# Sums of squares moved to GpSimd in float32, and VectorE's scale sums moved to PSUM, in an eight-core transformer block

## The diff under test

- `square_sum` on TensorE is gone. GpSimd adds each half's squares (bfloat16, 128x512) to a float32 row in SBUF (`add_squares`, two per pair); the row shares its place with `Tr`. Silu of the same half in the next pair now waits for this addition (`gs`) instead of the matmul.
- After the last pair, two float32 matmuls with ones (`onesf`) add the row over partitions.
- In `sum_pair` the running sum of 1024 columns lies in PSUM, banks 6 and 7. It is taken down to 512 columns (`Tu`, SBUF) while the second unit is added, so there are six instructions instead of five. One of them now stands in front of the first half's `gate`. The first two pairs keep the old way (`reduce_pair`).
- `RS` and `sc` have one buffer each instead of two.

```diff
--- before.py
+++ after.py
@@ -152,9 +152,10 @@
     Mm = at("Mm", 8, F32)
     Lt = at("Lt", 24, F32)
     Rc = at("Rc", 24, F32)
-    RS = [at("RS_%d" % i, 256, F32) for i in range(2)]
-    sc = [at("sc_%d" % i, 256, BF16) for i in range(2)]
+    RS = at("RS", 256, F32)
+    sc = at("sc", 256, BF16)
     Tr = at("Tr", 1024, F32)
+    gsum = at("gsum", 1024, F32, o=cur[0] - 4096)
     X0 = (cur[0] + 63) // 64 * 64
     H0 = X0 + 32768
     R0 = H0 + 131072
@@ -194,6 +195,8 @@
     As = [at("As_%d" % i, 2048, BF16, o=R0 + o * KB)
           for i, o in enumerate((4, 28))]
     ss_ = [at("ss_%d" % i, 512, BF16, o=R0 + (40 + i) * KB) for i in range(2)]
+    Tu = at("Tu", 512, F32, o=R0 + 46 * KB)
+    onesf = at("onesf", 128, F32, o=R0 + 42 * KB)
     E0 = R0 + 44 * KB
     mask = at("mask_sb", 256, BF16, o=E0)
     idb = at("idb_sb", 128, BF16, o=E0 + 512)
@@ -434,18 +437,40 @@
             for db in range(14, 16):
                 load_wo(db)
             load_pair(3)
+            def add_squares(j, hf):
+                n = 2 * j + hf
+                g = gsum[:, hf * 512:hf * 512 + 512]
+                e.wait_ge(S["sqr"], n + 1)
+                if j == 0:
+                    e.tensor_copy(g, ss_[hf][:, :]).then_inc(S["gs"], 1)
+                else:
+                    e.wait_ge(S["gs"], n - 1)
+                    e.tensor_tensor(g, g, ss_[hf][:, :], AL.add
+                                    ).then_inc(S["gs"], 1)
+
             for j in range(4, NPAIR):
+                add_squares(j - 4, 0)
                 e.wait_ge(S["gu_mm"], 2 * (j - 4) + 2)
                 load_pair(j)
+                add_squares(j - 4, 1)
+            for j in range(NPAIR - 4, NPAIR - 2):
+                add_squares(j, 0)
+                add_squares(j, 1)
+            e.wait_ge(S["af"], unit_of_pair(62, 1) + 1)
+            e.memset(onesf[:, :], 1.0).then_inc(S["gw"], 1)
             e.wait_ge(S["gu_mm"], 2 * 62)
             e.wait_ge(pq_st[0], 32)
             e.wait_ge(pq_st[1], 16)
             e.dma_start(out=WP[0][:, :], in_=wpq[0, :, :]
                         ).then_inc(wp_ld[0], 16)
+            for hf in range(2):
+                add_squares(NPAIR - 2, hf)
+            add_squares(NPAIR - 1, 0)
             e.wait_ge(S["gu_mm"], 2 * NPAIR)
             for t in (1, 2):
                 e.dma_start(out=WP[t][:, :], in_=wpq[t, :, :]
                             ).then_inc(wp_ld[t], 16)
+            add_squares(NPAIR - 1, 1)
             for t in range(NPQ, 16):
                 for x in range(4):
                     e.wait_ge(S["p_mm"], 4 * (t - 3) + x + 1)
@@ -606,7 +631,7 @@
                 n = 2 * j + hf
                 e.wait_ge(S["gu_mm"], n + 1)
                 if n >= 2:
-                    e.wait_ge(S["sum_mm"], n - 1)
+                    e.wait_ge(S["gs"], n - 1)
                 e.activation(ss_[hf][:, :], bank(gb(hf)), AF.Silu
                              ).then_inc(S["si"], 1)
 
@@ -629,7 +654,7 @@
                 if j < NPAIR:
                     silu(j, 0)
                     square(j, 0)
-            e.wait_ge(S["sum_mm"], 2 * NPAIR)
+            e.wait_ge(S["sum_mm"], 2)
             e.activation(inv[:, :], PS[:, 3072:4096], AF.Sqrt,
                          scale=1.0 / FFH, bias=eps_rms[:, 0:1]
                          ).then_inc(S["inv_a"], 1)
@@ -698,7 +723,7 @@
 
             def scale_view(u):
                 _a, _w, _c, g, f, b, _n = s_unit(u)
-                return sc[b][:, 0:f].unsqueeze(1).broadcast_to([128, g, f])
+                return sc[:, 0:f].unsqueeze(1).broadcast_to([128, g, f])
 
             def over(u):
                 a, f, n = s_unit(u)[0], s_unit(u)[4], s_unit(u)[6]
@@ -749,44 +774,67 @@
                 e.tensor_tensor(Tr[:, 0:256], Tr[:, 0:256], Tr[:, 256:512],
                                 AL.add).then_inc(S["tr"], 1)
                 e.wait_ge(S["tr"], n + 5)
-                e.tensor_tensor(RS[b][:, 0:128], Tr[:, 0:128], Tr[:, 128:256],
+                e.tensor_tensor(RS[:, 0:128], Tr[:, 0:128], Tr[:, 128:256],
                                 AL.add).then_inc(S["rp"], 1)
                 e.wait_ge(S["rp"], t + 1)
-                e.tensor_scalar(sc[b][:, 0:128], RS[b][:, 0:128], 1.0 / 128,
+                e.tensor_scalar(sc[:, 0:128], RS[:, 0:128], 1.0 / 128,
                                 1e-8, AL.mult, AL.max).then_inc(S["scl"], 1)
 
-            def sum_pair(j, step):
+            def reduce_pair(j):
 
                 u = unit_of_pair(j, 0)
                 a, c = s_unit(u)[0], s_unit(u + 1)[0]
                 n = 5 * NPQ + 4 * j
+                e.wait_ge(S["ab"], u + 1)
+                e.tensor_tensor(Tr[:, :], a[:, 0:1024], a[:, 1024:2048],
+                                AL.add).then_inc(S["tr"], 1)
+                e.wait_ge(S["ab"], u + 2)
+                for x in range(2):
+                    e.wait_ge(S["tr"], n + 1 + x)
+                    e.tensor_tensor(Tr[:, :], Tr[:, :],
+                                    c[:, x * 1024:x * 1024 + 1024], AL.add
+                                    ).then_inc(S["tr"], 1)
+                e.wait_ge(S["tr"], n + 3)
+                e.tensor_tensor(Tr[:, 0:512], Tr[:, 0:512], Tr[:, 512:1024],
+                                AL.add).then_inc(S["tr"], 1)
+                if j >= 1:
+                    e.wait_ge(S["ss"], j)
+                e.wait_ge(S["tr"], n + 4)
+                e.tensor_tensor(RS[:, :], Tr[:, 0:256], Tr[:, 256:512],
+                                AL.add).then_inc(S["rs"], 1)
+
+            def sum_pair(j, step):
+
+                u = unit_of_pair(j, 0)
+                a, c = s_unit(u)[0], s_unit(u + 1)[0]
+                n = 5 * NPQ + 4 * NPO + 5 * (j - NPO)
+                Tp = PS[:, 3072:4096]
                 if step == 0:
                     e.wait_ge(S["ab"], u + 1)
-                    e.tensor_tensor(Tr[:, :], a[:, 0:1024], a[:, 1024:2048],
+                    e.tensor_tensor(Tp, a[:, 0:1024], a[:, 1024:2048],
                                     AL.add).then_inc(S["tr"], 1)
-                elif step < 3:
-                    if step == 1:
-                        e.wait_ge(S["ab"], u + 2)
-                    e.wait_ge(S["tr"], n + step)
-                    e.tensor_tensor(Tr[:, :], Tr[:, :],
-                                    c[:, (step - 1) * 1024:step * 1024],
+                elif step == 1:
+                    e.wait_ge(S["ab"], u + 2)
+                    e.wait_ge(S["tr"], n + 1)
+                    e.tensor_tensor(Tp, Tp, c[:, 0:1024], AL.add
+                                    ).then_inc(S["tr"], 1)
+                elif step == 2:
+                    e.wait_ge(S["tr"], n + 2)
+                    e.tensor_tensor(Tu[:, :], Tp[:, 0:512], c[:, 1024:1536],
                                     AL.add).then_inc(S["tr"], 1)
                 elif step == 3:
                     e.wait_ge(S["tr"], n + 3)
-                    e.tensor_tensor(Tr[:, 0:512], Tr[:, 0:512],
-                                    Tr[:, 512:1024], AL.add
-                                    ).then_inc(S["tr"], 1)
+                    e.tensor_tensor(Tu[:, :], Tu[:, :], Tp[:, 512:1024],
+                                    AL.add).then_inc(S["tr"], 1)
+                elif step == 4:
+                    e.wait_ge(S["tr"], n + 4)
+                    e.tensor_tensor(Tu[:, :], Tu[:, :], c[:, 1536:2048],
+                                    AL.add).then_inc(S["tr"], 1)
                 else:
-                    if j >= 2:
-                        e.wait_ge(S["ss"], j - 1)
-                    e.wait_ge(S["tr"], n + 4)
-                    e.tensor_tensor(RS[j % 2][:, :], Tr[:, 0:256],
-                                    Tr[:, 256:512], AL.add
-                                    ).then_inc(S["rs"], 1)
-
-            def reduce_pair(j):
-                for step in range(5):
-                    sum_pair(j, step)
+                    e.wait_ge(S["ss"], j)
+                    e.wait_ge(S["tr"], n + 5)
+                    e.tensor_tensor(RS[:, :], Tu[:, 0:256], Tu[:, 256:512],
+                                    AL.add).then_inc(S["rs"], 1)
 
             def quantise_pair(j):
                 u = unit_of_pair(j, 0)
@@ -927,16 +975,18 @@
                     sum_pair(j + 2, 2)
                 if q:
                     scaled(u + 1)
+                if s:
+                    sum_pair(j + 2, 3)
                 if j < NPAIR:
                     gate(j, 0)
                 if q:
                     signed(u)
                 if s:
-                    sum_pair(j + 2, 3)
+                    sum_pair(j + 2, 4)
                 if q:
                     signed(u + 1)
                 if s:
-                    sum_pair(j + 2, 4)
+                    sum_pair(j + 2, 5)
             e.wait_ge(S["inv_a"], 1)
             e.reciprocal(inv[:, :], inv[:, :]).then_inc(S["inv_v"], 1)
             e.wait_ge(S["inv_v"], 1)
@@ -1140,7 +1191,7 @@
                 e.wait_ge(S["rs"], j + 1)
```

(21 more changed lines are left out.)

## The program it belongs to

```python
xn = _layernorm(x)                      # x: (4, 2048, 2048) float32
x = x + attention(xn) + ffn(xn)         # 16 heads of 128, causal

def ffn(x):                             # H = 8192
    gu = x @ ternary_quant(w_gate_up).T # w_gate_up: (2 * 8192, 2048)
    gate, up = jnp.split(gu, 2, axis=-1)
    h = silu(gate) * up
    hn = h * rsqrt(mean(h * h, axis=-1) + eps)
    return hn @ ternary_quant(w_proj).T # w_proj: (2048, 8192)

def ternary_quant(w):                   # groups of 64 neighbours in a row
    scale = clip(mean(abs(w)), 1e-8)    # per group, w in bfloat16
    return clip(round(w / scale), -1, 1) * scale
```

## The kernel as it stood

| what | value |
|---|---|
| time, three runs | 2294.47, 2514.57 (median), 2718.94 us |
| profiled execution, its own time | 2290.93 us |
| its span, slowest core (core 5) | 2289.4 us |
| spans of the 8 cores | 2275.5 to 2289.4 us |
| granted TensorE clock, 8 cores | 0.987 to 0.992 |
| PE (TensorE matmul) busy | 2210.5 us, 97% of the span |
| DVE (VectorE) busy | 1690.0 us, 74% |
| ACT (ScalarE) busy | 1011.9 us, 44% |
| POOL (GpSimd) busy | 94.4 us, 4% |
| chain that ended last | PE 90%, of it 39% on L1208 (`gate_up`), 1% on L1219 (`square_sum`) and 1% on L1143 (`scale_sum`) |
| DVE busy in the gate/up stage, 1200 to 1600 us | 351.14 of 400 us, with PE busy in all of it |

### Profiler output for the unedited kernel

The page is one execution under the profiler, slowest core; times in us unless marked ns, Lnnn a source line. Parts: engine busy times, 40 slices in busy tenths (PEclk is TensorE's granted clock), DMA queues, the critical chain, the costliest instruction groups (busy, mean ns, idle before and its releaser), DMA issues.

```text
span 2289.4 us, 31371 instructions; the slowest of 8 cores (2275.5 to 2289.4 us)
## 1 busy us (share of the span) xinstructions
PE 2210.5 (97%) x10432; PEld 1024.6 (45%) x10432; DVE 1690.0 (74%) x2342; ACT 1011.9 (44%) x1222; POOL 94.4 (4%) x182
## 2 busy tenths in 40 slices
PE   5999999899998799999999999999999999999999
PEld 2544444444444244444444444444444444444444
DVE  5556775665656625888888888888888738989982
ACT  4665554454554423444444333444444225555540
POOL 0000000000000000000000000000000000000000
PEclk9999999999999899999999999999999999999999
DMA  8974565655657695444443343444444255566541
GB/s 227 206 139 113 88 97 84 105 93 84 116 91 103 130 224 173 74 74 74 74 72 69 68 71 72 74 74 74 74 74 72 58 154 114 111 113 118 111 83 46
DMA packets 192637, 232.96 MB, mean 102 GB/s; under 512 B 158688, under 2 KB 158944, under 8 KB 181088
## 3 DMA queue, kind: packets, MB, share of 16 engines
q0 software_dynamic: 25632, 136.33, 34.9%
q1 hardware_dynamic: 164256, 76.80, 14.5%
q10 hardware_dynamic: 2592, 17.83, 2.3%
HBM read 300.12 MB, written 23.07 MB: 141 GB/s over the span
## 4 chain that ended last, share of the span: by engine, by line
PE 90%; DVE 3%; DMA 3%; issue 2%; ACT 1%; DVEq 0%; SPq 0%; POOL 0%; ACTq 0%; POOLq 0%
PE PS L1208 39%; PE PS L1240 19%; PE PS L1066 12%; PE PS L1167 7%; PE PS L1132 5%; PE PS L1123 3%; PE PS L1098 2%; DMA Wv_sb<-Wv 1%; DMA PTA<-P 1%; PE PS L1143 1%; PE PS L1219 1%; DVE st L672 1%; DVE Mn L870 1%; DMA xf<-x_kv 1%; PE PS L1059 1%
## 5 line engine op out<-in xcount | busy, mean ns | idle before, releaser
L1208 PE MATMUL PS<-XT,W 128*128 128x512 bf16 x4096 | 914.9, 379 | 0.0
L1208 PEld LDWEIGHTS PS<-XT,W 128*128 128x128 bf16 x4096 | 400.8, 98 | 477.6
L1240 PE MATMUL PS<-Hb,WP 128*128 128x512 bf16 x2048 | 442.2, 379 | 0.0
L1240 PEld LDWEIGHTS PS<-Hb,WP 128*128 128x128 bf16 x2048 | 200.3, 98 | 241.5
L563 ACT ACTIVATE P<-PS,Mn 128x1024 bf16<-128x1024 f32 (+1 forms) x192 | 172.9, 900 | 197.6 <-DVE Mn L870 188.1
L610 ACT ACTIVATE ss<-PS 128x512 bf16<-128x512 f32 x128 | 76.4, 597 | 405.4 <-PE PS L1208 405.4
L482 ACT ACTIVATE A<-W 128x2048 bf16<-128x2048 bf16 x128 | 243.0, 1901 | 0.0
L870 DVE TENSOR_REDUCE Mn<-PS 128x1 f32<-128x1024 f32 (+1 forms) x192 | 183.9, 958 | 74.3 <-PE PS L1098 60.5
L1066 PE MATMUL PS<-XT,Wk 128*128 128x512 bf16 x1024 | 232.5, 381 | 0.0
L707 DVE TENSOR_TENSOR A<-A,sc 128x2048 bf16<-128x2048 bf16 x180 | 219.7, 1222 | 13.6 <-DVE sc L802 11.4
L714 DVE TENSOR_TENSOR A<-A,sc 128x2048 bf16<-128x2048 bf16 x180 | 219.2, 1219 | 0.4
(11 more groups left out here) (97 smaller groups left out, 1835.6 us busy)
## 6 DMA issues: line engine op xcount, KB each, us to landing
W<-wgu POOLq DMA_DIRECT2D x64, 1024.0 KB, 8.1
WP<-wp POOLq DMA_DIRECT2D x52, 512.0 KB, 5.1
xf<-x_kv ACTq DMA_DIRECT2D x16, 1024.0 KB, 7.4
Wv_sb<-Wv POOLq DMA_DIRECT2D x16, 512.0 KB, 13.6
Wk<-Wk POOLq DMA_DIRECT2D x16, 512.0 KB, 6.6
accd<-ast SPq DMA_DIRECT2D x16, 512.0 KB, 4.3
acc<-accd SPq DMA_DIRECT2D x16, 512.0 KB, 5.2
out<-ost SPq DMA_DIRECT2D x15, 512.0 KB, 3.7
```

The source lines that it names most:

```text
L1208: ii = e.matmul(bank(gb(hf) + gu), w[:, k * 256 + gu * 128:k * 256 + gu * 128 + 128], XT4[:, 0, k, hf * 512:hf * 512 + 512], start=(k == 0 ...
L1240: return e.matmul(bank(pb(db) + hf), WP[db % 3][:, c * 128:(c + 1) * 128], Hb[:, c * TQ + hf * 512:c * TQ + hf * 512 + 512], start=(c == 0 ...
```

## A guess before measuring

TensorE was taken to set the pace, with VectorE next: 2291 - 28 for removed matmuls + 3 at the end = 2266 us, raised to 2272 for small losses in some pairs, range 2259 to 2350.

## Timing with the edit

Change in run time: +2.4%.

The changed kernel takes 2352.4 us (median of four runs), 1.0245 times the time before, with a 95% interval of 1.0225 to 1.0265. The forecast was 2272 us, with a range of 2259 to 2350. Comparisons and times from here on leave out runs in which a whole die ran slower; what remains is 2348.7, 2350.6 and 2354.2 us for the changed kernel and 2294.3 and 2294.5 for the one before.

The account below looks back on a forecast made before the run.

Parts of the forecast that it names:

- all but undisturbed: Gate/up stage: 2266 us if VectorE isn't disturbed by GpSimd; a small loss in some pairs was likely, so 2272.
- the full collision: Gate/up pairs: each GpSimd addition holds VectorE up for its whole length, 2.8 us a pair; about one chance in five.
- the strongest way to slower: Gate/up pairs: GpSimd additions block VectorE, 2.1 us a pair beyond its room over 62 pairs, thus about 2396 us.
- 1.4 us per addition: GpSimd's addition of 512 columns: guessed at twice VectorE's 0.69 us for 512 float32 columns, as no row prices it.
- the 0.7 of room: Gate/up pair: VectorE's slack before TensorE needs the weights, 1.2 us before the change, shrinking to about 0.7 us.
- the forecast's own sum: Slower case: 2.8 us a pair held up, less 0.7 of room, over 62 pairs on top of 2266 us.
- The gain: TensorE in the gate/up stage: 128 matmuls with ones removed, 0.22 us each, together 28 us.
- The hand-over to the last projection: After the last pair: GpSimd's last addition, about 1.4 us, then two float32 matmuls, 1.7 us; 3 us added.
- The extra sum instruction, the row in PSUM and the single buffers: VectorE's sums: one instruction more, under 0.1 us, within its room; single buffers free, their waits met earlier in the pair.

## Looking back

### Why the prediction was wrong

- The main cause. Each addition of GpSimd (float32 row plus bfloat16 squares, both in SBUF) held up the VectorE instruction with two SBUF operands that came next, for about 0.95 us. Of the six instructions that sum a pair's weights for their scales, the first went from 1.22 to 2.18 us, and the fifth took 1.64 where its 512 columns need 0.69. That is 1.9 us a pair, VectorE took over the pace from TensorE, and a pair went from 14.68 to 15.46 us, the stage from 929.5 to 975.8. With the additions left out the stage took 902.5 us and the kernel 0.9916 of before; with all additions kept, but moved beside a sum instruction with one operand in PSUM and into VectorE's idle time, it took 903.1 us, and the kernel 2277 to 2280 us. Both show that this collision, and nothing else in the change, cost the time of the stage.
- The step that failed. The prediction took VectorE as all but undisturbed, since it idles 1.6 us before each second gate (the product of Silu and the up half) and some sums have an operand in PSUM, and it gave the full collision one chance in five. But the additions don't choose their moment: they start when ScalarE has squared. In the pair read closely, at 1502.85 and 1513.29 us, VectorE was in an is_gt and in the first signed instruction of the quantisation, with a sum of two SBUF operands behind each. The idle time and the instructions with one SBUF operand came later, when the addition had already been let in. The timeline of before, read for the VectorE instruction that runs at the end of each square (L616) and the one behind it, shows this already; both times the next one is a sum with two SBUF operands (L765, L776):

```profile
1505.32 1.23 DVE L707 TENSOR_TENSOR A<-A,sc 128x2048 bf16<-128x2048 bf16 x1 [0.17 <-DVE sc L802]
1505.72 0.62 ACT L616 ACTIVATE ss<-Hb 128x512 bf16<-128x512 bf16 x1
...
1506.46 1.22 DVE L765 TENSOR_TENSOR Tr<-A 128x1024 f32<-128x1024 bf16 x1
...
1513.88 1.22 DVE L722 SCALAR_TENSOR_TENSOR W<-W,A 128x1024 uint32<-128x1024 uint32 x1
1514.05 0.63 ACT L616 ACTIVATE ss<-Hb 128x512 bf16<-128x512 bf16 x1 [2.47 <-DVE Hb L903]
1515.01 0.69 DVE L776 TENSOR_TENSOR Tr<-Tr 128x512 f32<-128x512 f32 x1
```

- The Trainium skill, page "SBUF — State Buffer", section "Who interferes with whom", says that a VectorE instruction with two SBUF inputs and a GpSimd instruction that reads SBUF block one another, whichever starts second. This was named as the strongest way to slower. The traces agree with it in both directions: held with two SBUF operands (2.18 us), not held with one in PSUM (1.22 us), and whichever was already running went first.
- The price given to that way was too high. 1.4 us per addition was a guess; 0.95 us was measured. With 1.9 instead of 2.8 us a pair, less the 0.7 of room, the forecast's own sum gives 1.2 x 62 = 74 us on 2266, so 2340. The stage shows 975.8 us against the 902.5 without additions, 73.3 more.
- The gain was sized well. Taking 128 matmuls with ones away was put at 28 us; without collisions the stage lost 27.0. The hand-over to the last projection was put at 3 us more, with 1.7 for two float32 matmuls and 1.4 for an addition. It took 2.3 more: the addition 1.15 us and one float32 matmul 1.1, as the other ran before the last square.
- The extra sum instruction, the row in PSUM and the single buffers were put at nothing, and with the additions left out they cost nothing. The one wait behind them in the changed kernel, 0.43 us of VectorE for the scale matmul, came up because TensorE, now late, ends that matmul (at 1517.46 us) after VectorE has finished its gate (at 1517.13).
- The rest, some 12 us between 2340 and 2352, isn't in the stage. In the profiled execution the slowest core began the stage at 925.8 us, and the median core at about 909; before, these were 912.5 and 906. In other executions of the kernel before, the slowest core's span lay between 3 and 23 us above the median core's, so this may be spread between cores; no run settles it.

### What to carry to other kernels

Before work is given to an idle GpSimd, find out in the timeline which VectorE instruction runs when its input becomes ready, and whether that one and the next read two operands from SBUF. If they do, count nearly the addition's whole length on VectorE's path (here 0.95 of 1.15 us, twice a pair) and compare the sum with VectorE's room per step (here 1.9 against 0.7 us). Two waits that shift GpSimd's work beside an instruction with an operand in PSUM, or into idle time, made the same work free; the row in PSUM paid only together with them (stage 903.1 us with it, 924.7 without).

### What was not expected of the hardware

GpSimd did not starve behind a VectorE that is busy 96% of the time (383.93 of 400 us). In the changed kernel an addition that came while a VectorE instruction was running mostly got in at that instruction's end, although the next one was already lined up, and then the next one waited. It isn't certain: with the row back in SBUF, 16 additions between 960 and 1760 us let three VectorE instructions pass first and read 3.30 us. Where an addition got in, both rows carry the wait. The addition reads 1.22 to 2.10 us where it needs 1.15 alone, and the held instruction has its own time plus 0.95, with no idle time named before it. A wait of this kind is found by comparing means of the same shape in the two profiles, not in the list of waits, where VectorE shows none of it.
